# Routed network after graph attention: statistics of three graphs taken inside the attention, normalising ahead of the sign work, gathers between groups of down weights

## The chip, the cores and the metric

One kernel launch on one core of a Trainium2 chip. The metric is the device time of the launch in microseconds (us): the median of several runs of the same kernel. Engines are called as in the profile: PE (TensorE; PEld is its weight load), DVE (VectorE), ACT (ScalarE), POOL (GpSimd), SP (SyncE, which issues most transfers).

## The reference, cut to what matters

The kernel computes four residual steps on x, 4 graphs of 512 rows of 512 numbers. The change lies at the seam of the first two.

```python
x = x + gat(ctx_512, layernorm(x), ...)          # graph attention, 2 layers, 8 heads
x = x + routed_ffn(layernorm(x), ...)            # the routed network
x = x + cross_attention(layernorm(x), ctx_512, ...)
x = x + gated_ffn(layernorm(x), ...)             # its down weights: fwht(. * SU_dp) folded in

def routed_ffn(x, Wr, br, W1, b1, W2, b2):       # x is normalised here
    logits = (x @ Wr + br)[..., 0]
    weights, idx = top_k(logits, k)              # 64 rows of each graph
    tokens = sort(idx); rw = softmax(weights), in the order of tokens
    fx = x[tokens]
    out = gelu(fx @ W1 + b1) @ W2 + b2
    return x.at[tokens].add(rw * out)
```

The last factor of a Hadamard transform and the signs SU_dp are put into the weights W_down while the routed network runs: 16 blocks of 128 x 512, in four groups, are multiplied by a 128 x 128 Hadamard matrix on PE, signed on ACT and stored. They have nothing to do with the routed network; they fill its gaps.

## The kernel before, in words

x lies in SBUF as `x_res`, 16 tiles of 128 rows (tile = graph * 4 + t). The stages are blocks: a block begins when all engines have ended the one before.

**Graph attention (`gat_step`).** One loop over 256 steps i, the same on every engine, each with its own offsets. A step is one tile of 128 query rows of one head. ACT makes the leaky ReLU (L470) and the exponential (L476), DVE adds the mask and takes the minimum (L644), PE turns the result (L378), DVE copies it (L585), PE multiplies it with the features (L391). The exponential of step i needs DVE's L644 of step i, and the ReLU buffer has two places. Segments of 32 steps run in the order given by `SEGMENTS`: layer 0 of graphs 0 and 1, layer 1 of graphs 0 and 1, then the same for graphs 2 and 3. In layer 1 the result of each pair of heads is turned back and added into `x_res` by `x_add` (L598); the last such addition of graph 0 is at step 119, of graph 1 at 151, of graph 2 at 247, of graph 3 after the last step. Beside this DVE makes the masks of graphs 1 to 3 (`mask_of`, the first step of it at L521), 17 steps for each graph, those of graphs 2 and 3 at steps 97 to 125 and 129 to 157. POOL makes the ELU of each pair and, between pairs, butterflies on the down weights (L708, L713).

**Routed network (`routed_ffn_step`).** DVE takes `bn_stats` of 16 tiles of `x_res` (L1094) and `bn_aggr` (L1097), ACT a square root (L1063), DVE the scale and shift (`affine`). ACT normalises the 16 tiles into `y` (`normalize`, L1047). DVE takes a dot product of each with the routing row (`logits`, L1115). PE spreads the logits as rows (`rows`, L970); DVE counts, for every token, how many are larger (`count`, L1128), makes a one-hot matrix (L1133) and maxima. PE gathers the picked rows with it (`gather`, L980; p is a pair of graphs), ACT copies them to `fx_t` (`copy_picks`, L1058) and, in place, makes x + y (`add_y`, L1053). PE turns the one-hot matrix (`turn`, L991), DVE copies it; ACT takes exponentials of the logits (L1076); the totals follow, then the hidden layer (L1019), which waits for both copies of picks, for all signs and for the totals.

**Down weights (`DownWeights`).** Group g has four blocks. `matmuls(pe, g)` (L859) uses two PSUM banks: block k waits until block k - 2 has been signed. `sign(act, g)` (L869) signs them one by one. Group g is loaded by SP (`load`, L841) into one of two buffers: the load of group 2 waits for the four matmuls of group 0, and that of group 3 for those of group 1; the store of a group (`store`, L846) waits for its signs, and the signs of groups 2 and 3 wait for the stores of groups 0 and 1.

The order of work in this stage is the order in which it is written for each engine. On PE, before:

```python
down_weights.matmuls(pe, 0)
rows(0); rows(1)
for g in range(1, 4):
    down_weights.matmuls(pe, g)
gather(0); gather(1)
```

On DVE all loads of small tables (`small_loaded`, six of them, L942) are waited for ahead of `affine`; on SP the 4 MB of `ffn_w1` (L946) are issued behind `down_weights.load(sp, 2)`, and on ACT the 4 MB of `ffn_w2` (L1069) behind the last signs.

Of the kernel before, what the change touches and what calls it, by code (L numbers as in the profile page):

```python
# [28 lines left out]
P = 128  # L29
# [44 lines left out]

def gat_step(nc, sem, d, x_res, ident, ident_ready):

    with ExitStack() as ctx:
# [418 lines left out]
        def _(dve):  # L496
# [97 lines left out]
            def x_add(pair):  # L594
# [4 lines left out]
                                  ).then_inc(side_free, 1)  # L599

            def last_elu():
                pair = PAIRS - 1
# [20 lines left out]
            for i in range(STEPS + SIDE_LAG):  # L623
# [37 lines left out]
                for graph in range(1, B):  # L661
                    for n, (step, t) in enumerate(masks[graph]):
                        if i == mask_at(graph, n):
                            step(t)
                if pair_at(i, INVERSE) is not None:
                    inverse(pair_at(i, INVERSE))
# [206 lines left out]
def routed_ffn_step(nc, sem, d, x_res, ident, down_mixed, shared, next_stats, cross):  # L873

    with ExitStack() as ctx:
# [11 lines left out]

        stats, mean_var = sb("r_stats", [P, T, 6]), sb("r_mean_var", [P, T, 2])
        std, rstd = sb("r_std", [P, T]), sb("r_rstd", [P, T])
# [45 lines left out]
        def _(sp):  # L935
# [7 lines left out]
            sp.dma_start(least[:, :, :], d["least"]).then_inc(mask_loaded, 16)  # L943
            down_weights.load(sp, 1)
            down_weights.load(sp, 2)
            sp.dma_start(ffn_w1[:, :, :], d["ffn_w1"]).then_inc(w1_loaded, 16)  # L946
            down_weights.store(sp, 0)
# [16 lines left out]
        def _(pe):  # L964
# [34 lines left out]

            down_weights.matmuls(pe, 0)  # L1000
            rows(0)
            rows(1)
            for g in range(1, 4):
                down_weights.matmuls(pe, g)
            gather(0)
            gather(1)
            turn(0)
            turn(1)
# [34 lines left out]
        def _(act):  # L1043
# [17 lines left out]
            for p in range(2):  # L1061
                act.wait_ge(var_done, p + 1)
                act.activation(std[:, PAIR[p]], std[:, PAIR[p]], ACT.Sqrt).then_inc(std_done, 1)  # L1063
            down_weights.sign(act, 0)
            normalize(0)
            normalize(1)
            for g in range(1, 4):
                down_weights.sign(act, g)
            act.dma_start(ffn_w2[:, :, :], d["ffn_w2"]).then_inc(w2_loaded, 16)  # L1069
            add_y(0)  # L1070
            copy_picks(0)
            add_y(1)
            copy_picks(1)
            for g in range(4):
                act.wait_ge(max_ready, g + 1)
                act.activation(expo[:, g * NT:(g + 1) * NT], logit[:, g * NT:(g + 1) * NT], ACT.Exp,  # L1076
                               bias=neg_max[:, g:g + 1]).then_inc(exp_done, 1)
# [13 lines left out]
        def _(dve):  # L1091
            def statistics(p):
                for tile in range(p * PT, (p + 1) * PT):
                    dve.bn_stats(stats[:, tile, :], x_res[:, tile, :]).then_inc(stats_done, 1)  # L1094
                dve.wait_ge(stats_done, (2 * p + 1) * PT)
                for tile in range(p * PT, (p + 1) * PT):
                    dve.bn_aggr(mean_var[:, tile, :], stats[:, tile, :]).then_inc(stats_done, 1)  # L1097
                dve.wait_ge(stats_done, (2 * p + 2) * PT)
                dve.tensor_scalar(std[:, PAIR[p]], mean_var[:, PAIR[p], 1], LN_EPS, None, ALU.add
                                  ).then_inc(var_done, 1)  # L1100
# [59 lines left out]

            statistics(0)
            statistics(1)
            dve.wait_ge(small_loaded, 96)
            affine(0)
            affine(1)
            logits(0)
            logits(1)
# [1062 lines left out]
def build(nc, a, out):  # L2230
    with ExitStack() as ctx:
# [12 lines left out]
        with nc.Block() as block:  # L2244
            @block.sync
            def _(sp):
# [6 lines left out]
                               kcq=a["kcq"], wqr=a["wqr"], q_latent=q_latent),  # L2253
                 x_res, ident, ident_ready)
        shared = SharedRoom(nc, sem)
# [88 lines left out]
```

## Time and profile before

| what | value |
|---|---|
| runs | 1996.64, 1994.03, 1996.97 us; median 1996.64 |
| profiled execution | 1999.18 us, its span 1997.3 us |
| PE busy over the span | 1859.9 us (93%) |
| DVE | 1315.6 us (66%) |
| ACT | 989.0 us (50%) |
| POOL | 853.6 us (43%) |

How to read it: the graph attention ends and the routed network begins 480.6 us after the start of the span; the cross attention begins at 621 us. PE's large share is made in the last two stages. In the first 620 us the engine that others wait for changes from stretch to stretch, so the rows below are taken stretch by stretch. A row of the timeline gives the start of a run of like instructions, the time that it took, engine, line, operation, what it writes and reads, how many, and in brackets the idle time of the engine ahead of it with the instruction that ended it. Neighbouring DVE or ACT instructions overlap by some 0.08 us, so a run of eight shows more truly what one of them costs than a single row. An fp32 matmul shows as two records, so x16 of L859 are eight matmuls, and x64 of L980 one gather of 32.

### The profile page before, as it was taken

The numbers are of one execution on the slowest core, as the hardware profiler recorded it, in microseconds if no ns is written. First come the engines' busy times: TensorE is split into PE (matmuls) and PEld (weight loads), VectorE is DVE, ScalarE is ACT, GpSimd is POOL, SyncE is SP. The second block draws the span as 40 slices with busy tenths as digits, with TensorE's granted clock in tenths as the row PEclk, the third lists the DMA queues.
The fourth block names the chain that finished last, engine by engine and source line by source line (L and its number), as shares of the span: only waits on it lengthen the run. The fifth ranks groups of instructions, "written<-read, shape, count | busy, mean of one in ns | idle before, by whom it ended". The sixth has DMA issues, their size and how long they took to land. (4 is left out here: it accounts for less than half of the span.)

```text
span 1997.3 us, 25282 instructions
## 1 busy us (share of the span) xinstructions
PE 1859.9 (93%) x8708; PEld 1337.1 (67%) x8708; DVE 1315.6 (66%) x2725; ACT 989.0 (50%) x2084; POOL 853.6 (43%) x577
## 2 busy tenths in 40 slices
PE   5899879996798899899999999999899999999999
PEld 2444434453574677688878877887677777777776
DVE  7988999897605676678777887887544333433443
ACT  5888878885621455456555555565321212121121
POOL 0456565663010445455665575557222222322221
PEclk7999999998898899999999999999999999999999
DMA  5413121313723356455546555545101010100002
GB/s 170 122 53 95 51 81 52 94 57 112 296 81 104 120 179 182 124 153 169 149 132 185 155 147 169 165 132 184 54 16 32 17 32 16 32 16 20 28 0 85
DMA packets 84269, 202.95 MB, mean 102 GB/s; under 512 B 9648, under 2 KB 35504, under 8 KB 77360
## 3 DMA queue, kind: packets, MB, share of 16 engines
q1 hardware_dynamic: 82224, 194.19, 32.1%
q10 hardware_dynamic: 1920, 7.14, 1.0%
q8 instruction: 72, 1.18, 0.3%
q14 instruction: 53, 0.43, 0.1%
HBM read 119.77 MB, written 31.20 MB: 76 GB/s over the span
## 5 line engine op out<-in xcount | busy, mean ns | idle before, releaser
L1463 POOL TENSOR_SCALAR x_expo<-x_expo,x_rsums 128x512 f32<-128x512 f32 x256 | 400.8, 1572 | 369.1 <-DVE x_rsums L1738 367.6
L1634 ACT ACTIVATE x_expo<-x_score_ps,x_neg_max 128x512 f32<-128x512 f32 x256 | 176.4, 689 | 209.9 <-DVE x_neg_max L1733 209.8
L1994 POOL TENSOR_TENSOR f_z_low<-f_z,f_z_high 128x512 fp32r<-128x512 f32 x64 | 82.9, 1296 | 439.6 <-ACT f_z_high L2119 439.6
L2194 DVE SCALAR_TENSOR_TENSOR f_z<-f_up_ps,f_scale_now,f_silu 128x512 f32<-128x512 f32 x64 | 48.1, 751 | 305.0 <-PE f_up_ps L2043 304.8
L378 PEld LDWEIGHTS g_turn_ps<-ident,g_expo 128*128 128x128 f32 x1024 | 116.8, 146 | 161.3 <-DVE g_probs_t L585 123.1
L1812 DVE TENSOR_TENSOR x_probs_low<-x_turn_ps,x_probs_high 128x512 fp32r<-128x512 f32 x256 | 176.2, 689 | 56.3 <-ACT x_probs_high L1669 55.4
L476 ACT ACTIVATE g_expo<-g_expo,g_neg_max 128x512 f32<-128x512 f32 x256 | 182.7, 714 | 50.3 <-DVE g_neg_max L644 49.8
L378 PE MATMUL g_turn_ps<-ident,g_expo 128*128 128x128 f32 x1024 | 166.7, 291 | 34.6 <-DVE g_probs_t L585 31.4
L1570 PE MATMUL x_out_ps<-x_o_now,x_latent_high 128*128 128x512 f32 x512 | 192.7, 417 | 4.3 <-DVE x_res L1826 2.3
L1733 DVE TENSOR_REDUCE x_neg_max<-x_score_ps 128x1 f32<-128x512 f32 x256 | 169.6, 684 | 33.2 <-PE x_score_ps L1480 31.9
L585 DVE COPY g_probs_t<-g_turn_ps 128x512 f32<-128x512 f32 x256 | 174.7, 683 | 24.7 <-PE g_turn_ps L378 23.3
L2201 DVE TENSOR_TENSOR x_res<-x_res,f_down_ps 128x512 f32<-128x512 f32 x256 | 172.9, 685 | 27.0 <-PE f_down_ps L2054 26.5
L644 DVE CUSTOM_DVE_ANT_0 g_expo<-g_relu_ps,g_mask 128x512 f32<-128x512 f32 x256 | 174.2, 680 | 7.1 <-ACT g_relu_ps L470 5.5
L470 ACT ACTIVATE g_relu_ps<-g_neigh,g_self_cols 128x512 f32<-128x512 f32 x256 | 172.5, 674 | 4.9 <-DMA g_neigh<-score_rows 4.9
L2115 ACT ACTIVATE f_silu<-f_gate_ps,f_scale_now 128x512 f32<-128x512 f32 x64 | 44.0, 688 | 251.7 <-PE f_gate_ps L2043 251.4
L1669 ACT ACTIVATE x_probs_high<-x_turn_ps 128x512 fp32r<-128x512 f32 x256 | 153.3, 599 | 8.7 <-PE x_turn_ps L1555 6.0
L1480 PE MATMUL x_score_ps<-x_k_stack,x_q_stack 128*128 128x512 f32 x512 | 140.4, 395 | 2.7 <-ACT x_expo L1634 2.7
L1555 PEld LDWEIGHTS x_turn_ps<-ident,x_expo 128*128 128x128 f32 x1024 | 121.8, 143 | 28.3 <-issue 15.4
L391 PE MATMUL g_out_ps<-g_probs_t,g_feat 128*64 128x512 f32 x512 | 140.3, 628 | 0.0
L1555 PE MATMUL x_turn_ps<-ident,x_expo 128*128 128x128 f32 x1024 | 136.7, 277 | 1.3 <-POOL x_expo L1463 1.2
L2119 ACT ACTIVATE f_z_high<-f_z 128x512 fp32r<-128x512 f32 x64 | 40.4, 632 | 185.9 <-DVE f_z L2194 185.9
L2054 PE MATMUL f_down_ps<-f_w_low,f_z_high 128*128 128x512 f32 x256 | 108.4, 423 | 10.0 <-DVE x_res L2201 4.8
(267 smaller groups left out, 4102.4 us busy)
## 6 DMA issues: line engine op xcount, KB each, us to landing
x_k_stack<-x_made SPq DMA_DIRECT2D x128, 256.0 KB, 4.9
x_o_now<-o_split SPq DMA_DIRECT2D x24, 1024.0 KB, 5.1
g_neigh<-score_rows SPq DMA_DIRECT2D x64, 256.0 KB, 3.1
x_q_stack<-x_made SPq DMA_DIRECT2D x128, 128.0 KB, 2.3
x_w_now<-w_split SPq DMA_DIRECT2D x24, 640.0 KB, 4.1
o_split<-x_o_now SPq DMA_DIRECT2D x8, 1024.0 KB, 8.1
f_raw<-in_up_gate SPq DMA_DIRECT2D x16, 512.0 KB, 3.7
w_split<-x_w_now SPq DMA_DIRECT2D x8, 640.0 KB, 4.7
```

The costliest lines, as they stand in the source:

```text
L378: last = pe.transpose(turn_ps[i % 2][:, c * P:(c + 1) * P], expo[:, i % NE, c * P:(c + 1) * P], ident[:, :])
L470: act.activation(relu_ps[i % 2][:, :], neigh[:, head % NR, :], ACT.Prelu, bias=self_cols[:, segment % 2, t, head % GH:head % GH + 1], alph ...
L476: act.activation(expo[:, n % NE, :], expo[:, n % NE, :], ACT.Exp, bias=neg_max[:, n % 8:n % 8 + 1], scale=-1.0, accum_out=sums[:, n // PT ...
L585: dve.tensor_copy(probs_t[:, pair % 2, a, :, t * P:(t + 1) * P], turn_ps[i % 2][:, :].rearrange("p (k n) -> p k n", k=NT)).then_inc(turn_f ...
L644: dve.tensor_tensor_reduce(expo[:, i % NE, :], relu_ps[i % 2][:, :], mask[:, SEGMENTS[segment][1] % 2, i % NT, :], -1.0, BIG, ALU.add, ALU ...
L1463: pool.tensor_scalar(expo[:, n % NE, :], expo[:, n % NE, :], rsums[:, n % 8:n % 8 + 1], None, ALU.mult).then_inc(probs_ready, 1)
L1555: last = pe.transpose(turn_ps[n % 2][:, c * P:(c + 1) * P], expo[:, n % NE, c * P:(c + 1) * P], ident[:, :])
L1570: last = pe.matmul(out_ps[:, :], latent_split[v][:, (2 * m + a) % LS, t * P:(t + 1) * P], o_now[:, m % 2, w, a, :], start=(a == 0 and n == 0),
L1634: act.activation(expo[:, n % NE, :], score_ps[n % 2][:, :], ACT.Exp, bias=neg_max[:, n % 8:n % 8 + 1], accum_out=sums[:, n % 8:n % 8 + 1]) ...
L1733: dve.tensor_reduce(neg_max[:, n % 8:n % 8 + 1], score_ps[n % 2][:, :], AX.X, ALU.max, negate=True).then_inc(max_ready, 1)
L1812: dve.tensor_tensor(probs_split[LOW][:, head % 2, :, at], turn_ps[n % 2][:, :].rearrange("p (k n) -> p k n", k=NT), probs_split[HIGH][:, h ...
L2201: dve.tensor_tensor(x_res[:, b * NT + t, :], x_res[:, b * NT + t, :], down_ps[t % 2][:, :], ALU.add).then_inc(down_free, 1)
```

## The change

Five edits:

- In the graph attention DVE takes `bn_stats` of the four tiles of graphs 0, 1 and 2 (`next_statistics`) at 2, 4, 6 and 8 steps behind the graph's last `x_add`, that is at steps 121 to 127, 153 to 159 and 249 to 255, behind the mask step of the same i. They go to `next_stats`, which exists already. The routed network takes only the four of graph 3.
- DVE aggregates tiles 0 to 7 at once, then takes those four statistics, then aggregates tiles 8 to 15. It waits for the small tables behind `affine` instead of ahead of it.
- ACT normalises ahead of the signs of group 0; signs of groups 0 and 1 follow, those of group 2 come behind the first copy of picks and those of group 3 behind the second.
- PE makes both `rows` first, then groups 0 and 1, then gather 0, group 2, gather 1, group 3.
- SP issues the load of `ffn_w1` ahead of the load of group 2; ACT's load of `ffn_w2` now stands behind the signs of group 1.

```diff
@@ -72,7 +72,7 @@
-def gat_step(nc, sem, d, x_res, ident, ident_ready):
+def gat_step(nc, sem, d, x_res, ident, ident_ready, next_stats):
@@ -597,6 +597,13 @@
                                   ).then_inc(side_free, 1)
+
+            final_pair = [SEGMENTS.index((1, graph)) * GP + GP - 1 for graph in range(B)]
+
+            def next_statistics(graph, t):
+                dve.wait_ge(side_free, freed("back", final_pair[graph]))
+                tile = graph * NT + t
+                dve.bn_stats(next_stats[:, tile, :], x_res[:, tile, :])
@@ -662,6 +669,10 @@
                             step(t)
+                for graph in range(B - 1):
+                    since = i - (PT * final_pair[graph] + BACK + SIDE_LAG)
+                    if since in (2, 4, 6, 8):
+                        next_statistics(graph, since // 2 - 1)
                 if pair_at(i, INVERSE) is not None:
@@ -885,7 +896,7 @@
-        stats, mean_var = sb("r_stats", [P, T, 6]), sb("r_mean_var", [P, T, 2])
+        stats, mean_var = next_stats, sb("r_mean_var", [P, T, 2])
         std, rstd = sb("r_std", [P, T]), sb("r_rstd", [P, T])
@@ -942,8 +953,8 @@
             down_weights.load(sp, 1)
+            sp.dma_start(ffn_w1[:, :, :], d["ffn_w1"]).then_inc(w1_loaded, 16)
             down_weights.load(sp, 2)
-            sp.dma_start(ffn_w1[:, :, :], d["ffn_w1"]).then_inc(w1_loaded, 16)
             down_weights.store(sp, 0)
@@ -997,13 +1008,14 @@
-            down_weights.matmuls(pe, 0)
             rows(0)
             rows(1)
-            for g in range(1, 4):
-                down_weights.matmuls(pe, g)
+            down_weights.matmuls(pe, 0)
+            down_weights.matmuls(pe, 1)
             gather(0)
+            down_weights.matmuls(pe, 2)
             gather(1)
+            down_weights.matmuls(pe, 3)
             turn(0)
@@ -1061,16 +1073,17 @@
                 act.activation(std[:, PAIR[p]], std[:, PAIR[p]], ACT.Sqrt).then_inc(std_done, 1)
-            down_weights.sign(act, 0)
             normalize(0)
             normalize(1)
-            for g in range(1, 4):
-                down_weights.sign(act, g)
+            down_weights.sign(act, 0)
+            down_weights.sign(act, 1)
             act.dma_start(ffn_w2[:, :, :], d["ffn_w2"]).then_inc(w2_loaded, 16)
             add_y(0)
             copy_picks(0)
+            down_weights.sign(act, 2)
             add_y(1)
             copy_picks(1)
+            down_weights.sign(act, 3)
             for g in range(4):
@@ -1089,13 +1102,10 @@
         def _(dve):
-            def statistics(p):
-                for tile in range(p * PT, (p + 1) * PT):
-                    dve.bn_stats(stats[:, tile, :], x_res[:, tile, :]).then_inc(stats_done, 1)
-                dve.wait_ge(stats_done, (2 * p + 1) * PT)
+            def aggregate(p):
                 for tile in range(p * PT, (p + 1) * PT):
                     dve.bn_aggr(mean_var[:, tile, :], stats[:, tile, :]).then_inc(stats_done, 1)
-                dve.wait_ge(stats_done, (2 * p + 2) * PT)
+                dve.wait_ge(stats_done, PT + p * (NT + PT))
                 dve.tensor_scalar(std[:, PAIR[p]], mean_var[:, PAIR[p], 1], LN_EPS, None, ALU.add
@@ -1158,11 +1168,14 @@
-            statistics(0)
-            statistics(1)
-            dve.wait_ge(small_loaded, 96)
+            aggregate(0)
+            for tile in range(T - NT, T):
+                dve.bn_stats(stats[:, tile, :], x_res[:, tile, :]).then_inc(stats_done, 1)
+            dve.wait_ge(stats_done, PT + NT)
+            aggregate(1)
             affine(0)
             affine(1)
+            dve.wait_ge(small_loaded, 96)
             logits(0)
@@ -2251,7 +2264,7 @@
                                kcq=a["kcq"], wqr=a["wqr"], q_latent=q_latent),
-                 x_res, ident, ident_ready)
+                 x_res, ident, ident_ready, next_stats)
         shared = SharedRoom(nc, sem)
```

What moves shows best in the order of instructions on three engines. Line numbers of the changed kernel are larger by 7 to 13 (L644 is L651, L869 is L880, L859 is L870, L980 is L991, L1047 is L1059).

The first place is DVE in the graph attention at steps 127 to 129, where the mask of graph 3 begins (L521). Before:

```order
L644 ISA g_expo,g_neg_max<-g_relu_ps,g_mask 128x512
L644 ISA g_neg_max 128x1
L585 COPY g_probs_t<-g_turn_ps 128x4x128
L644 ISA g_expo,g_neg_max<-g_relu_ps,g_mask 128x512
L644 ISA g_neg_max 128x1
L585 COPY g_probs_t<-g_turn_ps 128x4x128
L644 ISA g_expo,g_neg_max<-g_relu_ps,g_mask 128x512
L644 ISA g_neg_max 128x1
L521 TENSOR_SCALAR g_mask<-x_res,g_mean_var,g_rstd 128x512
```

and now:

```order
L651 ISA g_expo,g_neg_max<-g_relu_ps,g_mask 128x512
L651 ISA g_neg_max 128x1
L606 BN_STATS next_stats<-x_res 128x6
L585 COPY g_probs_t<-g_turn_ps 128x4x128
L651 ISA g_expo,g_neg_max<-g_relu_ps,g_mask 128x512
L651 ISA g_neg_max 128x1
L585 COPY g_probs_t<-g_turn_ps 128x4x128
L651 ISA g_expo,g_neg_max<-g_relu_ps,g_mask 128x512
L651 ISA g_neg_max 128x1
L521 TENSOR_SCALAR g_mask<-x_res,g_mean_var,g_rstd 128x512
```

The last statistics of graph 0 (L606) stand ahead of the copies, the mask additions and the mask of graph 3; three more like it stand ahead of this piece, at steps 121, 123 and 125.

The second place is ACT at the start of the routed network. Before:

```order
L1063 ACTIVATE r_std<-r_std 128x8 x2
L869 ACTIVATE d_mixed<-r_hidden_ps,d_signs 128x512 x4
L1047 ACTIVATE r_y<-x_res,r_shift,r_rstd 128x512 x16
L869 ACTIVATE d_mixed<-r_hidden_ps,d_signs 128x512 x12
L1069 DMA r_ffn_w<-in_ffn_w 128x8192
L1053 ACTIVATE x_res<-x_res,r_shift,r_grow 128x512 x8
L1058 ACTIVATE r_fx_t<-r_fx_ps 128x4x128
L1053 ACTIVATE x_res<-x_res,r_shift,r_grow 128x512 x8
L1058 ACTIVATE r_fx_t<-r_fx_ps 128x4x128
```

and now:

```order
L1075 ACTIVATE r_std<-r_std 128x8 x2
L1059 ACTIVATE r_y<-x_res,r_shift,r_rstd 128x512 x16
L880 ACTIVATE d_mixed<-r_hidden_ps,d_signs 128x512 x8
L1080 DMA r_ffn_w<-in_ffn_w 128x8192
L1065 ACTIVATE x_res<-x_res,r_shift,r_grow 128x512 x8
L1070 ACTIVATE r_fx_t<-r_fx_ps 128x4x128
L880 ACTIVATE d_mixed<-r_hidden_ps,d_signs 128x512 x4
L1065 ACTIVATE x_res<-x_res,r_shift,r_grow 128x512 x8
L1070 ACTIVATE r_fx_t<-r_fx_ps 128x4x128
L880 ACTIVATE d_mixed<-r_hidden_ps,d_signs 128x512 x4
```

The sixteen normalisations (`r_y`) have come to the front; the second half of the signs (`d_mixed`) has moved behind the copies of the picks (`r_fx_t`).

The third place is PE in the same stage, up to the second gather. Before:

```order
L859 MATMUL r_hidden_ps<-d_turned,d_hadamard 128x512 x4
L970 MATMUL r_row_ps<-ident,r_logit 128x128 x16
L859 MATMUL r_hidden_ps<-d_turned,d_hadamard 128x512 x12
L980 MATMUL r_fx_ps<-r_onehot,r_y 128x128 x64
L991 MATMUL r_side_ps<-ident,r_onehot 128x128 x4
```

and now:

```order
L981 MATMUL r_row_ps<-ident,r_logit 128x128 x16
L870 MATMUL r_hidden_ps<-d_turned,d_hadamard 128x512 x8
L991 MATMUL r_fx_ps<-r_onehot,r_y 128x128 x32
L870 MATMUL r_hidden_ps<-d_turned,d_hadamard 128x512 x4
L991 MATMUL r_fx_ps<-r_onehot,r_y 128x128 x32
L870 MATMUL r_hidden_ps<-d_turned,d_hadamard 128x512 x4
L1002 MATMUL r_side_ps<-ident,r_onehot 128x128 x4
```

The two gathers (`r_fx_ps`), which stood together behind all 16 blocks of down weights (`r_hidden_ps`), now stand behind 8 and 12 of them, with the last four ahead of the turns of the one-hot matrix.

## Rows read from the trace of the kernel before

**Rows 1.** Windows, graph attention: length, busy PE, PEld, DVE, ACT, POOL.

```profile
240.00:260.00 20.00, 13.69 (x79) 7.00 (x77) 20.00 (x41) 16.43 (x36) 13.13 (x7) 0.99 0.24 73
313.00:338.00 25.00, 22.51 (x115) 10.81 (x114) 24.72 (x60) 24.51 (x57) 19.40 (x12) 1.00 0.13 43
458.00:468.00 10.00, 8.94 (x54) 4.85 (x55) 9.84 (x24) 9.62 (x22) 4.43 (x4) 1.00 0.08 23
```

**Rows 2.** Timeline, DVE, routed network: start, us, engine, line, work, [idle before].

```profile
480.63 4.85 DVE L1094 BATCH_NORM_STATS2 r_stats<-x_res 128x6 f32<-128x512 f32 x8 [0.33 <-PEq L77]
...
498.09 0.69 DVE L1115 CUSTOM_DVE_ANT_0 r_scratch<-r_y,r_wr_row 128x512 f32<-128x512 f32 x1 [5.34 <-ACT r_y L1047]
...
515.03 1.66 DVE L1133 TENSOR_SCALAR r_onehot<-r_slots,r_rank 128x128 f32<-128x128 f32 x8
```

**Rows 3.** Timeline, ACT, routed network.

```profile
492.13 1.25 ACT L869 ACTIVATE d_mixed<-r_hidden_ps,d_signs 128x512 f32<-128x512 f32 x2
...
497.26 11.37 ACT L1047 ACTIVATE r_y<-x_res,r_shift,r_rstd 128x512 f32<-128x512 f32 x16
...
535.78 0.60 ACT L1058 ACTIVATE r_fx_t<-r_fx_ps 128x512 f32<-128x512 f32 x1 [0.82 <-PE r_fx_ps L980]
...
545.85 0.86 ACT L1076 ACTIVATE r_expo<-r_logit,r_neg_max 128x4 f32<-128x4 f32 x4
```

**Rows 4.** Timeline, PE, from the second logit rows to the hidden layer.

```profile
509.69 1.97 PE L970 MATMUL r_row_ps<-ident,r_logit 128*128 128x128 f32 x8 [3.67 <-DVE r_logit L1118]
511.45 9.65 PE L859 MATMUL r_hidden_ps<-d_turned,d_hadamard 128*128 128x512 f32 x16
523.37 1.98 PE L859 MATMUL r_hidden_ps<-d_turned,d_hadamard 128*128 128x512 f32 x4 [2.26 <-DMA d_turned<-down_turned]
...
528.43 7.31 PE L980 MATMUL r_fx_ps<-r_onehot,r_y 128*128 128x128 f32 x64
...
543.74 0.60 PE L991 MATMUL r_side_ps<-ident,r_onehot 128*128 128x128 f32 x4
...
547.97 3.70 PE L1019 MATMUL r_hidden_ps<-r_fx_t,r_ffn_w 128*128 128x256 f32 x16
```

**Rows 5.** Windows, routed network; after POOL come PEclk, DMA share, GB/s.

```profile
503.00:512.00 9.00, 4.28 (x17) 3.67 (x18) 8.90 (x29) 5.63 (x8) 0.00 (x0) 0.50 0.99 370
512.00:521.00 9.00, 8.99 (x16) 2.99 (x14) 8.96 (x29) 4.81 (x7) 0.00 (x0) 0.79 0.56 179
...
548.00:576.00 28.00, 27.82 (x130) 24.19 (x130) 1.22 (x8) 8.29 (x16) 3.76 (x3) 1.00 0.48 158
```

**Rows 6.** SP issues the last small load; its DMA line (us to landing).

```profile
484.53 0.43 SPq L942 DMA_DIRECT2D r_ones<-in_ones  x1
...
r_ones<-in_ones SPq DMA_DIRECT2D x1, 64.0 KB, 6.3
```

**Rows 7.** The last store of signed weights, by tile, and its landing.

```profile
L846 SPq DMA_DIRECT2D down_mixed<-d_mixed x1: 319/319/319, 529.3 to 529.3; - x1
...
DMA to landing us min/median/max: 15.9/15.9/15.9
```

**Rows 8.** Timeline, POOL and DVE, where the mask of graph 3 begins.

```profile
255.07 4.57 POOL L713 TENSOR_TENSOR g_room<-g_room,b_scale 128x2048 f32<-128x2048 f32 x1
...
256.40 3.52 DVE L521 TENSOR_SCALAR g_mask<-x_res,g_mean_var,g_rstd 128x512 f32<-128x512 f32 x1
```

**Rows 9.** Timeline, ACT and DVE, around graph 1's last addition.

```profile
306.45 0.72 ACT L476 ACTIVATE g_expo<-g_expo,g_neg_max 128x512 f32<-128x512 f32 x1 [0.31 <-DVE g_neg_max L644]
...
311.23 0.68 DVE L644 CUSTOM_DVE_ANT_0 g_expo<-g_relu_ps,g_mask 128x512 f32<-128x512 f32 x1
...
312.30 0.71 ACT L476 ACTIVATE g_expo<-g_expo,g_neg_max 128x512 f32<-128x512 f32 x1
```

**Rows 10.** Timeline, DVE and PE, the last head rows of the graph attention.

```profile
468.01 1.28 DVE L585 COPY g_probs_t<-g_turn_ps 128x512 f32<-128x512 f32 x2
...
468.76 0.66 PE L378 MATMUL g_turn_ps<-ident,g_expo 128*128 128x128 f32 x4
```

## The prediction

> **What bounds the kernel at the seam.** I read the slices of the page first, then windows and timelines of the last third of the graph attention and of the routed network. The chain of waits on the page was no help: it ends in the last two stages, where PE is packed, and the change touches nothing there. So a microsecond won or lost before the cross attention reaches the end almost whole, and the question is who sets the pace where the edits are.
>
> In the graph attention it is DVE or ACT, by stretch. In the first two windows of [rows 1] the reader is to see DVE busy 20.00 of 20.00 us (ACT 16.43), then ACT 24.51 of 25.00 with DVE at 24.72: where a graph's statistics are added, DVE has nothing to spare, and behind it ACT has nothing. The third window, shortly ahead of the end, has DVE at 9.84 of 10.00 us.
>
> In the routed network it is a chain across engines. DVE's sixteen statistics, beginning at 480.63 [rows 2], end in ACT's first sign at 492.13, four of which stand ahead of the normalising at 497.26 [rows 3]. DVE's first dot product at 498.09 waits for that. From there DVE runs without a gap to the first one-hot matrix, and PE's second logit rows begin at 509.69, released by DVE [rows 2, 4]. After that PE is the chain: 12 blocks of down weights, two gathers, turns, and the hidden layer at 547.97 [rows 4]. From there PE is busy 27.82 of 28.00 us [rows 5], and on through the stage. I therefore measure the routed part by one time, the start of the hidden layer.
>
> **Part 1, the routed network: earlier by 8.2 us.** All times are on the old clock, as if the attention ended where it did.
>
> Eight statistics take 4.85 us [rows 2], 0.605 each; twelve fewer are 7.3 us. ACT's normalising can begin at 492.13 - 7.3 = 484.8, and not at 497.26: the rest, 5.1, is the four signs that are moved. Sixteen take 11.37 us [rows 3], so `y` is complete at 496.2.
>
> But the dot products need the routing row, behind the wait for all six small loads. The last was issued at 484.53 and landed 6.3 us later, at 490.8 [rows 6]. That wait was hidden behind the statistics; now it is what is late next. Its transfers and what stands ahead of them on SP are unchanged, so the first dot product moves from 498.09 only to 490.9, 7.2 us, and not the 12.4 that ACT's move alone would give. ACT stays ahead of DVE from then on. More than 7.2 is excluded, since the loads don't move. Less is possible: the 4 MB of `ffn_w1` are now issued 11 us earlier, right behind them. The nearest row is a store that ran beside such a load and took 15.9 us [rows 7], 9.6 more than the small load's 6.3, which would leave -2.4 of this term. But that store was issued behind its 4 MB and on another queue, and the small loads stand ahead of theirs on the same one; I take 0 and keep a third of it, 3.2, for the range.
>
> DVE's stretch to the second logits is unchanged, so PE's second rows begin at 509.69 - 7.2 = 502.5, and the first one-hot matrix is ready at 515.03 + 1.66 - 7.2 = 509.5 [rows 2, 4]. PE's rows take 1.76 us, then eight blocks of down weights 9.65 [rows 4]: the same eight as before in length, with the same slow start at half clock [rows 5]. They end at 513.9, so the gather no longer waits for DVE but follows them. It takes 7.35 us (528.43 to the copy at 535.78) [rows 3, 4], to 521.25.
>
> Then group 2: a pair of matmuls is 1.98 us [rows 4], less some overlap. The third needs a sign that ACT makes behind the copy of picks (0.60) and at 0.63 each [rows 3]; that is 1.3 us of ACT against 1.9 of PE, so PE hardly waits, and four take 3.5 (3.5 to 4.8, the latter at the mean of 9.65 over eight). Second gather from 524.75 to 532.1, group 3 to 535.6. The turns began at 543.74 and the hidden layer at 547.97 [rows 4], 4.2 later, which gives 539.8. ACT's exponentials must not come later: last sign at 536.4, then a table load and 0.86 us [rows 3], 538.5, while DVE still copies the turns. 547.97 - 539.8 = 8.2 us; the ends are 2.4 (3.2 for the loads and 1.3 for each of the two groups) and 8.2.
>
> What runs past on the queues: `ffn_w1` was needed late and comes earlier. SP's loads for the cross attention wait for the last store, now issued at 536.4. The last store before took 15.9 us [rows 7], so at worst they start at 552.3, some 16 us ahead of PE's first use of them behind the hidden layer: hidden.
>
> One store may show. ACT now issues the 4 MB of `ffn_w2` at 514.8, in the moment in which SP stores group 1, and the signs of group 3 at 533.0 wait for that store. The one store that ran beside such a load took 15.9 us [rows 7]: landing at 530.7, 2.3 us in time. With the load of group 3 also in flight (1 MB more to the 5, so a fifth of 15.9 or 3.2 us) it costs up to 0.9; I take 0. The Trainium skill (DMA: Bandwidth & Descriptors, section on queues, rings and completion order) says that each DMA engine takes packets from its queues in turn, so a 1 MB store should be through when the other queue has moved about as much, long before the 4 MB. The row disagrees: 15.9 us is the time of the whole load. By the skill the store is no risk at all; by the row it is 2.3 us from one.
>
> **Part 2, the graph attention: later by 5.5 us.** Each of the twelve statistics costs DVE the same 0.605 us; the three groups lie under different cover.
>
> *Graph 0, steps 121 to 127.* DVE is full, so two of the four, ahead of step 124's reciprocal that releases POOL, delay everything: 1.21 us. The other two fall into a wait that is there anyway. The mask of graph 3 at 256.40 took 3.52 us [rows 8], where its kind takes a half of one, because POOL's long operation at 255.07 held it until 259.64. POOL moves by 1.21 only, so DVE comes to that wait 1.21 later than POOL does and is let go at the same time. Cost 1.21; ends 0 (POOL doesn't move) and 2.42 (nothing hidden).
>
> *Graph 1, steps 153 to 159.* ACT waits for DVE last at 306.45 [rows 9]; the two statistics ahead of that cost 1.21. For the other two ACT has a margin: DVE's addition at 311.23 ends 0.39 ahead of the exponential at 312.30 that needs it [rows 9]. 1.21 - 0.39 = 0.82. Together 2.03; ends 1.2 and 2.42.
>
> *Graph 2, steps 249 to 255.* DVE idles 0.16 of the last 10 us [rows 1], so 2.42 - 0.16 = 2.26. The last of the four stands directly ahead of the copies at 468.01, of which PE's next turn, at 468.76, needs the first [rows 10]; DVE's idle time comes only behind that turn, too late for it. Ends 1.2 and 2.42.
>
> Sum 5.5; ends 2.4 and 7.3.
>
> **The sum.** 5.5 - 8.2 = -2.7 us. The profiled execution, 1999.18 us (span 1997.3), lies 2.54 above the median of the runs, 1996.64; all is counted as a difference, so I predict 1996.64 - 2.7 = 1993.9. No change can be told from one within 0.2%, 4.0 us.
>
> **Rivals.**
>
> *The attention swallows more.* If POOL's long operation isn't pushed back, the statistics of graph 0 are free, and those of graphs 1 and 2 cost only the lower ends: 2.4. Then -5.8, 1990.8. For: the windows show ACT at 16.43 of 20 where graph 0's lie. Against: DVE there is at 20.00, and POOL is released by DVE.
>
> *The work only changes place.* All twelve cost 7.3 in the attention, and the routed part gains no more than these twelve, 7.3, say because each of the two split groups costs half a microsecond more. The change then only carries work from one place to the other: 1996.6. For: DVE is full. Against: the visible wait on POOL.
>
> *The clock comes late.* PE starts the routed stage at the lower of its two levels, 1.2 GHz (0.50 in the first window of [rows 5]), and reaches 2.4 only in the second (mean 0.79), after the second logit rows and some blocks of down weights. Now less work stands ahead of the first gather. Each microsecond of work at 1.2 GHz is 0.5 us lost, so if the clock came 14 us later than in the old order the 2.7 would turn into more than +4; at half clock through all eight blocks (+4) and the first gather (+7.3) it is +8.6, 2005.2. Against: the rows and blocks ahead of the rise are the same as before, and as dense. It is the one that ends slower.
>
> **How the numbers follow.** The ends of the two sums give -5.8 and +4.9, each only if all its terms go one way. Forecast 0.58, its own range -5 to 0; attention swallows more 0.22; only moved 0.14; clock late 0.06. The forecast's own range reaches beyond -4.0 with about a fifth of its chance (0.12), so faster is 0.12 + 0.22 = 0.34, slower 0.06, same 0.60. The range leaves out the slower rival and the outer part of the fast one: 1989.5 to 1998.0.
>
> **What would show it.** Right: the first dot product some 10.3 us behind the start of the routed stage (before 17.5), released by a DMA and not by ACT; the hidden layer 59.2 us behind that start (before 67.4); the attention ending 5.5 us later, with the second mask step of graph 3 again stretched to over 2 us by POOL. Wrong: an end of the attention within 3 us of 480.6 or beyond 487; a wait of ACT's signs or PE's blocks on a store or load of down weights of more than a microsecond; a granted clock of 0.50 in the first gather; a changed time behind the hidden layer.

## The result and the profile after

| | us |
|---|---|
| before, median of 22 runs | 1997.22 (1992.82 to 2000.98) |
| after, median of 22 runs | 1992.90 (1988.02 to 1998.89) |
| ratio, 95% interval | 0.9979 (0.9971 to 0.9987), so -4.2 us (-5.8 to -2.6) |
| profiled execution after | 1988.02, its span 1986.2 |

The kernel is faster: the interval lies wholly below 1, and the median ratio, 0.9979, on the 0.2% line (0.998) that the prediction drew, so its "same" and "faster" can't be told apart. 1993.9 had been predicted, -2.7 from the 1996.64 of the three runs known then; -2.7 lies inside the interval, near its end.

The spans of the two profiled executions differ by 11.1 us, more than the change is worth, so a single pair of traces must be cut at points with equal code on both sides. Three cuts do it: the mask addition of step 120 (nothing is edited ahead of it), the first DVE instruction of the routed network, and the start of the hidden layer.

| stretch | before | after | difference |
|---|---|---|---|
| step 0 to step 120 | 218.88 | 215.82 | same code |
| step 120 to routed network | 241.38 | 245.88 | +4.50 (predicted +5.5) |
| routed network to hidden layer | 67.34 | 59.39 | -7.95 (predicted -8.2) |
| hidden layer to the end of the span | 1449.33 | 1444.41 | same code |

+4.50 - 7.95 = -3.45, inside the measured interval. The other 7.6 us are unlike executions of like code, taken up at the end.

**Routed network.** DVE's timeline after (start, us, engine, line, work, idle before); L1173 answers to L1094 and L1125 to L1115 of [rows 2]:

```profile
482.40 0.64 DVE L1107 BATCH_NORM_AGGREGATE r_mean_var<-next_stats 128x2 f32<-128x6 f32 x8 [0.33 <-PEq L77]
...
483.15 2.46 DVE L1173 BATCH_NORM_STATS2 next_stats<-x_res 128x6 f32<-128x512 f32 x4
...
492.72 0.69 DVE L1125 CUSTOM_DVE_ANT_0 r_scratch<-r_y,r_wr_row 128x512 f32<-128x512 f32 x1 [5.46 <-DMA r_ones<-in_ones]
...
502.17 0.68 DVE L1125 CUSTOM_DVE_ANT_0 r_scratch<-r_y,r_wr_row 128x512 f32<-128x512 f32 x1
```

Four statistics are left of sixteen. The first dot product starts 10.32 us behind the stage's start instead of 17.46, and its bracket names the last small load and no longer ACT: 5.46 us in which ACT was making `y` and DVE was held by the wait for all six small loads. The routing row itself, which the dot product needs, was issued at 483.7 and took 5.2 us; it was there at 488.9, 3.8 us before the sixth load (`r_ones`) let DVE go. A wait for the routing row alone was not tried. The sixteenth starts 9.45 us behind the first, where it was 10.57: DVE now finds all of `y` made, while before it followed ACT's normalising, 11.37 us for sixteen [rows 3], tile by tile.

PE's timeline after, to set beside [rows 4]:

```profile
503.19 1.97 PE L981 MATMUL r_row_ps<-ident,r_logit 128*128 128x128 f32 x8 [3.19 <-DVE r_logit L1128]
504.94 9.33 PE L870 MATMUL r_hidden_ps<-d_turned,d_hadamard 128*128 128x512 f32 x16
514.11 7.31 PE L991 MATMUL r_fx_ps<-r_onehot,r_y 128*128 128x128 f32 x64
521.26 3.85 PE L870 MATMUL r_hidden_ps<-d_turned,d_hadamard 128*128 128x512 f32 x8
524.94 7.31 PE L991 MATMUL r_fx_ps<-r_onehot,r_y 128*128 128x128 f32 x64
532.51 1.98 PE L870 MATMUL r_hidden_ps<-d_turned,d_hadamard 128*128 128x512 f32 x4 [0.26 <-DMA d_turned<-down_turned]
535.74 1.98 PE L870 MATMUL r_hidden_ps<-d_turned,d_hadamard 128*128 128x512 f32 x4 [1.25 <-ACT d_mixed L880]
537.56 0.60 PE L1002 MATMUL r_side_ps<-ident,r_onehot 128*128 128x128 f32 x4
...
541.79 3.70 PE L1031 MATMUL r_hidden_ps<-r_fx_t,r_ffn_w 128*128 128x256 f32 x16
```

From the second rows to the end of the second gather PE runs without a gap, and group 2 takes its 3.85 us unbroken. In the old order PE waited three times between the second rows and the turns, 2.26 us [rows 4] and twice more:

```profile
526.61 1.98 PE L859 MATMUL r_hidden_ps<-d_turned,d_hadamard 128*128 128x512 f32 x4 [1.26 <-ACT d_mixed L869]
...
536.52 7.38 PE L980 MATMUL r_fx_ps<-r_onehot,r_y 128*128 128x128 f32 x64 [0.78 <-ACT r_fx_t L1058]
```

Yet the stretch from the second rows to the hidden layer is no shorter, 38.28 us before and 38.60 after: the four blocks that came over from ahead of the rows, and new waits in group 3, have taken the place of these waits. The routed network's whole gain lies ahead of the second rows.

In the new order group 3 is torn in two pairs, the first behind a DMA, the second behind a sign. ACT's timeline after shows who held that sign:

```profile
486.92 11.39 ACT L1059 ACTIVATE r_y<-x_res,r_shift,r_rstd 128x512 f32<-128x512 f32 x16 [0.17 <-DVE r_shift L1117]
...
514.32 0.35 ACTq L1080 DMA_DIRECT2D r_ffn_w<-in_ffn_w  x1
...
532.28 0.60 ACT L1070 ACTIVATE r_fx_t<-r_fx_ps 128x512 f32<-128x512 f32 x1 [0.82 <-PE r_fx_ps L991]
535.00 1.26 ACT L880 ACTIVATE d_mixed<-r_hidden_ps,d_signs 128x512 f32<-128x512 f32 x2 [2.12 <-DMA down_mixed<-d_mixed]
```

The first sign of group 3 waits 2.12 us for the store of group 1. That store by tile, in the half microsecond in which it is issued (line, duration of the issue, start, and its landing):

```profile
L857 SPq DMA_DIRECT2D down_mixed<-d_mixed x1: 601/601/601, 515.0 to 515.0; - x1
...
  ACT d_mixed L880: 2.1, 1
...
DMA to landing us min/median/max: 19.9/19.9/19.9
```

It took 19.9 us beside the 4 MB of `ffn_w2`, issued by ACT 0.7 ahead; the load of group 3, issued at 514.3, took 18.2.

**The clock.** Windows after (length, busy PE, PEld, DVE, ACT, POOL, PEclk, DMA share, GB/s), from the second rows to the first gather:

```profile
503.20:505.00 1.80, 1.80 (x9) 1.80 (x10) 1.80 (x5) 0.00 (x0) 0.00 (x0) 0.50 1.05 455
505.00:514.20 9.20, 9.20 (x18) 3.33 (x18) 9.16 (x31) 4.81 (x7) 0.00 (x0) 0.80 0.33 85
514.20:521.00 6.80, 6.80 (x63) 6.80 (x62) 5.41 (x18) 6.32 (x9) 0.00 (x0) 1.00 1.05 414
```

1.2 GHz for the rows, a rise within the eight blocks (0.80 on the mean), 2.4 GHz in the gather: the clock did not come late.

**Graph attention.** The mask of graph 3 begins, after; timeline, POOL and DVE:

```profile
251.07 2.37 POOL L719 TENSOR_TENSOR g_room<-b_b 128x1024 f32<-128x1024 f32 x1
...
253.32 0.53 DVE L521 TENSOR_SCALAR g_mask<-x_res,g_mean_var,g_rstd 128x512 f32<-128x512 f32 x1
...
253.51 4.71 POOL L724 TENSOR_TENSOR g_room<-g_room,b_scale 128x2048 f32<-128x2048 f32 x1
...
254.99 3.52 DVE L521 TENSOR_SCALAR g_mask<-x_res,g_mean_var,g_rstd 128x512 f32<-128x512 f32 x1
```

and the first mask step before, which [rows 8] do not hold:

```profile
253.68 1.60 DVE L521 TENSOR_SCALAR g_mask<-x_res,g_mean_var,g_rstd 128x512 f32<-128x512 f32 x1
```

On one clock (2.73 us added to after, its lead at step 120) POOL's long operation comes 1.17 later and DVE's first mask step 2.37 later. The first mask step now falls where one operation of POOL ends and the next begins, and takes 0.53, not 1.60; the second is held for 3.52 as before and is done at 261.24, not 259.92. Of four statistics 1.3 us are left, and an idle of DVE, 0.69 us a few steps on in the kernel before and gone after, swallows part of them. The Trainium skill (SBUF — State Buffer, section on who interferes with whom) has GpSimd and VectorE share one pair of ports as an exclusive lock: where both need it, whoever issues first holds it for the whole instruction. The rows agree: the second mask step begins 1.5 us into POOL's long operation and ends 0.3 us behind its end, where the third, at 261.44, takes 0.54.

### The profile page after: what moved, and what is told of

It reads as the page before. It is cut to its first block and busy times, and to the rows that moved or that the text cites. A ratio compares the mean times of both kernels' runs of the same rounds, so it can differ in the third digit from the quotient of the medians.

```text
span 1986.2 us, 25282 instructions
## 1 busy us (share of the span) xinstructions
PE 1850.2 (93%) x8708; PEld 1331.8 (67%) x8708; DVE 1311.7 (66%) x2725; ACT 989.9 (50%) x2084; POOL 853.8 (43%) x577
## 5 line engine op out<-in xcount | busy, mean ns | idle before, releaser
L651 DVE CUSTOM_DVE_ANT_0 g_expo<-g_relu_ps,g_mask 128x512 f32<-128x512 f32 x256 | 174.1, 680 | 7.2 <-ACT g_relu_ps L470 5.8
```

The costliest lines, as they stand in the source:

```text
L651: dve.tensor_tensor_reduce(expo[:, i % NE, :], relu_ps[i % 2][:, :], mask[:, SEGMENTS[segment][1] % 2, i % NT, :], -1.0, BIG, ALU.add, ALU ...
```

## The experiments

Two tables sum them up; each kernel is explained below them. Stage times come from the cuts above: attention is step 120 to the routed network, dot and hidden the start of the first dot product and of the hidden layer behind the routed network's start; "sum" is the change of attention and hidden together against before.

| kernel | attention | dot | hidden | sum |
|---|---|---|---|---|
| before | 241.38 | 17.46 | 67.34 | |
| after | 245.88 | 10.32 | 59.39 | -3.5 |
| e1_stats_only | 246.95 | 13.70 | 62.97 | +1.2 |
| e2_order_only | 241.34 | 12.72 | 62.26 | -5.1 |
| e3_small_first | 247.10 | 5.47 | 55.29 | -6.3 |
| e4_idle_steps | 241.14 | 10.41 | 59.05 | -8.5 |
| e5_w2_later | 246.39 | 11.20 | 58.61 | -3.7 |
| e6_all | 241.75 | 5.51 | 53.59 | -13.4 |
| e7_graph0_at_lock | 242.37 | 10.45 | 59.06 | -7.3 |
| e8_graph0_open | 243.91 | 10.30 | 59.11 | -5.7 |

| kernel | median (us) | ratio to before, 95% | in us |
|---|---|---|---|
| e1_stats_only | 1995.26 | 0.9999 (0.9987 to 1.0011) | -0.2 |
| e2_order_only | 1992.25 | 0.9983 (0.9971 to 0.9995) | -3.4 |
| e3_small_first | 1987.82 | 0.9967 (0.9949 to 0.9985) | -6.6 |
| e4_idle_steps | 1987.37 | 0.9957 (0.9944 to 0.9970) | -8.6 |
| e6_all | 1980.70 | 0.9922 (0.9909 to 0.9934) | -15.6 |

e5, e7 and e8 were run for their traces alone, one execution each. Every sum of a timed kernel lies inside its interval, so the cuts measure what the runs do. How far one trace can be trusted, the attention shows: after, e1, e3 and e5 have the same attention code and took 245.88 to 247.10, so the change costs 4.5 to 5.7 us there, 5.2 on the mean, and the 4.50 of the pair above is the low end.

**The statistics alone (e1).** PE, ACT, SP and the wait for the small tables as before:

```diff
+            down_weights.matmuls(pe, 0)
             rows(0)
             rows(1)
-            down_weights.matmuls(pe, 0)
-            down_weights.matmuls(pe, 1)
+            for g in range(1, 4):
+                down_weights.matmuls(pe, g)
...
+            down_weights.sign(act, 0)
             normalize(0)
             normalize(1)
...
+            dve.wait_ge(small_loaded, 96)
             affine(0)
```

> Statistics of three graphs in the attention as in the change; the routed network's order on every engine as before. Attention, by how far the last head step lags step 120: theory (the four statistics of graph 0 mostly hidden, the others not) +4.4 us; rival (all twelve paid) +7.3. Hidden layer behind the start of the routed stage, 67.3 before: theory 64.1, as the signs of group 0 still stand ahead of normalising and their matmuls start only when the first group has landed, so the 7.3 us of DVE shrink to 3.2; rival (the statistics are the gain) 60.0. Total: theory +1.3 us against the kernel before, rival 0 to -3.

DVE's first dot product and what released it:

```profile
497.63 0.69 DVE L1123 CUSTOM_DVE_ANT_0 r_scratch<-r_y,r_wr_row 128x512 f32<-128x512 f32 x1 [2.76 <-ACT r_y L1058]
```

It still waits for ACT, whose normalising began 12.86 us behind the stage's start, behind four signs paced by PE. The routed network wins 4.4 us and the attention loses 5.6: moving the twelve statistics alone gives nothing. Both sides came out about a microsecond larger than the theory had them and nearer to it than to the rivals; the timed total, -0.2 (-2.6 to +2.2), cannot part its +1.3 from the rival's 0 to -3.

**The order alone (e2).** All sixteen statistics back in the routed network:

```diff
-                    if since in (2, 4, 6, 8):
+                    if since in ():
...
             def aggregate(p):
+                for tile in range(p * PT, (p + 1) * PT):
+                    dve.bn_stats(stats[:, tile, :], x_res[:, tile, :]).then_inc(stats_done, 1)
```

> The new order on PE, ACT and SP and the later wait for the small tables; all sixteen statistics stay in the routed network. Theory: attention unchanged (0), first dot product 12.5 us behind the start of the routed stage (17.5 before, 10.3 in the change), hidden layer at 62.7 (59.4 in the change), so -4.7 us in total, about 1 us better than the change itself. Rival (the statistics carry the gain): hidden layer at 66 or later, total within 1.5 us of the kernel before.

DVE's first dot product in its timeline:

```profile
491.93 0.69 DVE L1128 CUSTOM_DVE_ANT_0 r_scratch<-r_y,r_wr_row 128x512 f32<-128x512 f32 x1 [0.61 <-ACT r_y L1059]
```

PE's timeline at the start of the hidden layer:

```profile
541.47 1.09 PE L1031 MATMUL r_hidden_ps<-r_fx_t,r_ffn_w 128*128 128x256 f32 x2
```

The small loads are hidden again (0.61, for ACT), and the hidden layer comes 62.26 behind the start. The attention is as long as before, to 0.04. The order and the later wait alone thus give as much as the whole change. With them in place the moved statistics cost at least 4.5 in the attention and return 62.26 - 59.39 = 2.9, because the loads are what is late next. Of e2's gain 4.7 us are the earlier dot product; from its second rows to the hidden layer it takes 38.05 us. No run moves PE's gathers alone.

**The small loads first (e3).** The change, with SP's six small tables ahead of the first 1 MB:

```diff
-            down_weights.load_small(sp)
-            down_weights.load(sp, 0)
...
                 sp.dma_start(dst, src).then_inc(small_loaded, 16)
+            down_weights.load_small(sp)
+            down_weights.load(sp, 0)
```

> The change, with the six small tables issued by SP ahead of the Hadamard matrix, the signs and the first group of down weights. Theory (the wait for the small tables holds the dot products): first dot product at 5.4 us behind the start of the stage instead of 10.3, now released by ACT; hidden layer at 55.5 instead of 59.4; total -7.5 us. Rival (something else, or the down weights that now land later, holds PE): hidden layer within 1 us of 59.4, total -3.5.

DVE's first dot product in its timeline:

```profile
490.78 0.69 DVE L1125 CUSTOM_DVE_ANT_0 r_scratch<-r_y,r_wr_row 128x512 f32<-128x512 f32 x1 [0.60 <-ACT r_y L1059]
```

The last small load landed 3.1 us after its issue and not 6.4, and was issued 2.2 us behind the stage's start instead of 3.9. DVE starts 4.85 earlier, follows ACT again (sixteen dot products in 10.47 us, not 9.45), and 4.1 arrive at the hidden layer, as the theory had it. The total, -6.3, stays behind the -7.5 expected because this execution's attention was the longest, 247.10.

**The statistics in DVE's idle steps (e4).** The trace of before has three places where DVE waits for PE: 3.66 us ahead of 343.63 and again ahead of 398.70, for a turn, and 2.78 ahead of 476.25, behind the last step, for the product with the features. Four statistics go into each:

```diff
-                    since = i - (PT * final_pair[graph] + BACK + SIDE_LAG)
-                    if since in (2, 4, 6, 8):
-                        next_statistics(graph, since // 2 - 1)
+                    if graph == 2 and 264 <= i < 268:
+                        next_statistics(graph, i - 264)
+                    elif i == (211, 179, None)[graph]:
+                        for t in range(NT):
+                            next_statistics(graph, t)
```

> The change, with the statistics at places where DVE stood idle in the trace of before: graph 0 at the end of step 211, graph 1 at the end of step 179 (3.66 us idle each, waiting for PE), graph 2 at steps 264 to 267, behind the last heads (2.78 us idle). Theory: the attention's last step lags as before (0 to 0.5 us instead of 4.4) and the tail to the start of the routed stage stays at its old length; hidden layer unchanged at 59.4; total -8. Rival (idle DVE time is not free, since PE's turns need DVE's copies at once): attention still +2 or more.

DVE's timeline where graph 1's now lie:

```profile
340.49 2.47 DVE L606 BATCH_NORM_STATS2 next_stats<-x_res 128x6 f32<-128x512 f32 x4
344.24 0.69 DVE L585 COPY g_probs_t<-g_turn_ps 128x512 f32<-128x512 f32 x1 [1.27 <-PE g_turn_ps L378]
```

DVE still waits 1.27 us for PE behind them: the four were free. So were the others, with 1.27 and 0.41 us of waiting left behind them; the attention is 241.14. The routed network keeps its gain.

**`ffn_w2` one group later (e5).**

```diff
-            act.dma_start(ffn_w2[:, :, :], d["ffn_w2"]).then_inc(w2_loaded, 16)
             add_y(0)
             copy_picks(0)
             down_weights.sign(act, 2)
+            act.dma_start(ffn_w2[:, :, :], d["ffn_w2"]).then_inc(w2_loaded, 16)
```

> The change, with ACT's load of the second hidden weights (4 MB) issued behind the signs of group 2 instead of behind those of group 1. Theory (the store of group 1 and the load of group 3 land late because they run beside those 4 MB): the waits of ACT for the store (2.1 us) and of PE for the load (0.3) are gone, hidden layer at 57.9 behind the start of the stage instead of 59.4. Rival (the store is slow by itself): the waits stay, hidden layer at 59.4.

ACT's timeline, the first sign of group 3:

```profile
537.32 1.49 ACT L880 ACTIVATE d_mixed<-r_hidden_ps,d_signs 128x512 f32<-128x512 f32 x2 [0.33 <-PE r_hidden_ps L870]
```

PE's timeline, group 3:

```profile
536.20 3.85 PE L870 MATMUL r_hidden_ps<-d_turned,d_hadamard 128*128 128x512 f32 x8
```

Both waits are gone: the store lands in 8.9 us and the load in 7.1. The small loads happened to land 0.9 later, which is why the hidden layer stands at 58.6 and not at the 57.9 expected; the effect is therefore read from the first dot product to the hidden layer: 47.41 us against 49.07, 1.7 us.

**Graph 0's statistics at two places (e7, e8).** Graphs 1 and 2 as in e4; graph 0's at steps 121 to 127 (e7), just ahead of the mask of graph 3, or at 137 to 143 (e8), behind its wait on POOL:

```diff
+                    elif graph == 0 and i in range(121, 121 + 8, 2):
+                        next_statistics(graph, (i - 121) // 2)
```

> Statistics of graphs 1 and 2 at DVE's idle steps; those of graph 0 at steps 121 to 127, where the change has them, ahead of the mask that waits for POOL. Theory (a part is hidden by that wait): attention +0.5 to +1.3 us. Rival (DVE is full, all is paid): +2.4.

> As the one before, with the statistics of graph 0 at steps 137 to 143, behind the masks that wait for POOL, where DVE is just as full and no such wait follows. Theory: all four are paid, attention +2.4 us, 1.2 to 1.9 more than at steps 121 to 127. Rival (the place does not matter): within 0.3 us of the other.

DVE's timeline of e7, the first two mask steps:

```profile
255.92 0.54 DVE L521 TENSOR_SCALAR g_mask<-x_res,g_mean_var,g_rstd 128x512 f32<-128x512 f32 x1
...
257.58 3.53 DVE L521 TENSOR_SCALAR g_mask<-x_res,g_mean_var,g_rstd 128x512 f32<-128x512 f32 x1
```

and of e8:

```profile
253.12 1.60 DVE L521 TENSOR_SCALAR g_mask<-x_res,g_mean_var,g_rstd 128x512 f32<-128x512 f32 x1
...
255.84 3.52 DVE L521 TENSOR_SCALAR g_mask<-x_res,g_mean_var,g_rstd 128x512 f32<-128x512 f32 x1
```

Behind the wait the four cost 2.5 us, their whole price; ahead of it 1.0. In e7 the first mask step slips between POOL's operations as in the changed kernel, in e8 it is held for 1.60 as before: 1.06 of the difference of 1.5 is in that row. The rest is within what executions with the same code differ by, so the row carries the reading and not the two sums.

**All three together (e6):** e4's places, e3's loads, e5's `ffn_w2`.

> The change with its statistics at DVE's idle steps, the small tables issued first and the load of the second hidden weights behind the signs of group 2. Theory (the three costs are independent): attention +0, hidden layer at 53.9, total -13 us against the kernel before. Rival (they cover one another): hidden layer at 55 or later and total above -10.

DVE's timeline, the first dot product:

```profile
484.93 0.69 DVE L1127 CUSTOM_DVE_ANT_0 r_scratch<-r_y,r_wr_row 128x512 f32<-128x512 f32 x1 [0.65 <-DMA r_ones<-in_ones]
```

PE's timeline, group 3 and the hidden layer:

```profile
525.09 3.85 PE L872 MATMUL r_hidden_ps<-d_turned,d_hadamard 128*128 128x512 f32 x8
...
533.01 3.70 PE L1033 MATMUL r_hidden_ps<-r_fx_t,r_ffn_w 128*128 128x256 f32 x16
```

Group 3 runs unbroken and the hidden layer stands 53.59 us behind the start. At 0.9922 this version beats both kernels; its gain is 3.7 times the change's.

## Why the prediction came out as it did

Both signs held: the attention got longer, the routed network shorter by more. In this pair of traces the first sum came out 1.0 smaller than predicted (0.3 smaller on the mean of the four executions with that attention code), the second 0.25 smaller. Not every step behind them held. Term by term:

- **Start of the dot products.** Predicted 10.3 us behind the stage's start, released by a DMA; 10.32, released by `r_ones`. The lower end, the small loads slowed by `ffn_w1` behind them on their queue, did not occur (6.4 us to land, 6.3 before).
- **DVE's stretch to the second rows.** Taken as unchanged, "without a gap". It was not: before, the dot products had been paced by ACT. 1.1 us more gain than predicted.
- **Blocks and gathers.** Second rows to first gather 11.4 predicted, 10.9 measured; gather to gather 10.85 and 10.83. The gather does follow the blocks.
- **The store of group 1.** This step failed, and it cost most. Its wait was taken at 0, with 0.9 as the end; ACT waited 2.12 us for it, and a wait of over a microsecond on such a store was one of the prediction's own signs of being wrong. The prediction counted 15.9 us for a store beside 4 MB, plus a fifth for the load in flight, 19.1; it took 19.9, and the sign was ready for it 17.9 us behind the issue, not 18.2. Second gather to hidden layer is 16.85 and not 15.05, and e5 gives 1.7 us back by moving the 4 MB alone. [rows 7] were not the only such row, either: before, the store of group 0 was issued half a microsecond behind `ffn_w1`, on the same queue, and took 17.4. By the rule of the Trainium skill (DMA: Bandwidth & Descriptors, queues, rings and completion order) each engine takes packets from its queues in turn. The trace agrees with this rule, but not with what the prediction read from it, that 1 MB is through when the other queue has moved about as much. After, from 520 to 529 us, the 4 MB (q10) and SP's queue (q1); packets, MB, share:

```profile
q10 hardware_dynamic: 94, 3.08, 79.2%
q1 hardware_dynamic: 96, 0.77, 20.4%
```

As many packets from one queue as from the other, but of 33 KB against 8. The load of group 3, first on SP's queue, so lands with the 4 MB (532.46 and 532.15), and the store behind it 2.5 us later, as in e5 (525.54 and 528.03), where the same load takes 7.1 us. That the packets' sizes set the time is read from these rows; no run changed them.
- **The three misses** (+1.1 and +0.5 won, 1.8 lost) nearly cancel, which is why 59.39 stands beside 59.2. That is luck, and the sum alone would have hidden it.
- **Graph 0** (steps 120 to 140): 1.21 predicted, 0.53 measured; the same code gave 0.54 in e1, 1.75 in e3, 1.04 in e5. The wait on POOL does hide about half, as argued: at the end of the second mask step DVE is 1.3 late in all four, and in e7. But the wait that was shortened was the first mask step's and not the second's, which stayed at 3.52. An idle of DVE behind it, 0 to 1.1 us in these executions, makes the rest of the difference.
- **Graph 1** (140 to 170): 2.03 predicted, 2.03 measured (2.64 in e1). **Graph 2** (from 248 on): 2.26 predicted, 1.35 up to step 255 and 0.60 behind it, 1.95 measured. DVE's rows after show the last statistics directly ahead of the copies that PE waits for, as predicted:

```profile
469.19 0.69 DVE L606 BATCH_NORM_STATS2 next_stats<-x_res 128x6 f32<-128x512 f32 x1
469.80 1.27 DVE L585 COPY g_probs_t<-g_turn_ps 128x512 f32<-128x512 f32 x2
```

Of the rivals, the late clock is excluded by the windows. That the work only changes place is what e1 shows for the statistics alone; the order is what made the difference. The attention swallowed a little more than forecast (4.5), far from the 2.4 of that rival. Another sign of error, a changed time behind the hidden layer, can't be read: 1449.3 before and 1444.4 after, but the eight experiments lie anywhere between 1445.9 and 1451.3. One sign named as proof of error was badly made: an end of the attention "within 3 us of 480.6". It ended at 482.40 although it had become 4.5 longer, since that execution was 2.7 ahead at step 120. A time measured from the start of the span could not decide it; a difference between two steps could.

## What to carry to other kernels

Moving work out of a critical stretch pays only where it lands in idle time of its engine: the same twelve statistics cost 4.5 to 5.7 us at full steps and nothing in three places where DVE waits for PE. When a wait is removed, look up what is late next; here it was six small loads behind 1 MB on their queue, worth another 4.1 us. And ask of each large transfer that moves earlier who waits for a small one beside it: count packets there, and not only bytes.

## What the runs showed of the hardware that was not expected

Like code does not take like time from one execution to the next. The first 120 attention steps, the same in every kernel here, took 215.8 to 220.0 us over the ten profiled executions, and the stretch from the hidden layer to the end 1444.4 to 1451.3; before had 1449.3 of these and after 1444.4, the shortest. One place of the difference is the start of the cross attention. A window of 7 us, 79 us behind the start of the hidden layer (columns as above), before:

```profile
627.00:634.00 7.00, 5.59 (x16) 4.32 (x16) 2.27 (x4) 1.19 (x2) 0.00 (x0) 0.50 0.93 251
```

and after:

```profile
620.80:627.80 7.00, 4.07 (x19) 2.98 (x18) 3.09 (x5) 1.68 (x3) 0.00 (x0) 0.97 0.91 251
```

PE was granted 1.2 GHz throughout in the one and nearly 2.4 in the other (0.97), on the same code. In matching windows of the experiments the clock was anywhere from 0.50 (e2, which also had the longest rest, 1451.3) to 0.82. What decides it was not tried, and single executions cannot say whether the change has a part in it; the timed interval has room for about 2 us beside the stage sum.
